# Sampled attention with score rows ordered by blocks of eight queries, each block on its own 20 context rows

## Chip, core and metric

One core of one Trainium2 chip runs the whole layer in one launch. The metric is the device time of that core in microseconds (us). All data are float32.

## What is computed

The layer has three stages: a sampled cross-attention over a context, a recurrent attention, and a layer of experts. Only the first one is changed. B is 64 sequences of 32 queries, D is 512, the context has 257 rows, and there are 16 heads of 32 features. Each query and head samples the context at 5 fractional positions.

```python
K = ctx @ Wk.T + bk;  V = ctx @ Wv.T + bv;  Qp = layernorm(x) @ Wq.T + bq
off = Qp @ Woff.T + boff                       # (B, 32 queries, 16 heads, 5)
loc = mod(arange(-3, 2) + off + query, 256)
ix  = ((loc / 256 * 2 - 1 + 1) * 257 - 1) / 2  # fractional row of the context
# rows i0 = floor(ix) and i0 + 1, weights w0 = 1 - dx and w1 = dx
sk = 0.5 * (w0 * K[i0] + w1 * K[i0 + 1]);  sv = 0.5 * (w0 * V[i0] + w1 * V[i0 + 1])
attn = softmax(Q . sk / sqrt(32)) over the 5 samples;  ctx = attn @ sv;  x = x + ctx @ Wo.T + bo
```

## The kernel before

The positions lie near the query, so only 44 rows of the context are worked on: rows 249 to 256 and 0 to 35 (`TAIL`, `HEAD`, `W`). `project_phase` computes the positions, tests that all of them fall in these rows (`bad`, `flag`), and `layer` then takes `attend_window_phase`; `attend_all_phase` is the other branch, for positions outside.

**Groups and pairs.** All phases go over 8 groups (`NG`) of 8 sequences (`BG`). In the window phase a group has 4 steps j (`PAIRS`) of two sequences. One step has U = 8 units: 2 sequences by 4 head groups. The 128 partitions of a unit are 4 heads by 32 queries (partition = head * 32 + query), its free dimension is the 44 rows.

**One step j of `attend_window_phase`:**
- POOL (GpSimd): `difference` (L528), row number minus position for 8 units, 5 samples and 44 rows, 1760 elements per partition. ACT (ScalarE): two passes over them (L531, L534) make the interpolation weights ("tent").
- PE (TensorE): `scores`, one product per unit of the keys with the block-diagonal queries `Qblk` (128 x 128) as stationary operand and 44 moving columns (L894). Each float32 product stands as two records in the trace.
- DVE (VectorE): `scores`, tent times scores (L539, 1760 elements), the sum over rows (L541), then maximum and subtraction; ACT takes the exponential; DVE `softmax` (L550 to L552).
- POOL: `weigh` (L556), tent times probability, 1760 elements. DVE: `weights`, the sum over the 5 samples in four additions of 8 x 44 elements (L566, L568 twice, L569), the last of which writes `A` (8 units, 64 columns each, columns 44 to 63 zero).
- PE: `turn` transposes A (L902); ACT copies it to `AT` (`turned`, L1008); PE: `context` multiplies it with V (16 records, L913); ACT copies the result out in four parts (L997).

**Per group besides:** PE `keys` (four parts e, L872) and `values` (four parts, L884), which read the context reordered by POOL (`reorder`, L774); DVE copies values (L804), ACT copies keys (L975). SP loads the next context and writes the queries straight into the diagonal blocks of `Qblk` with four transfers per group (L752).

**The order is written by hand.** `group` of PE has, for group t with n the next one: turn 0, values(n, 0), scores(t, 3), scores(n, 0), turn 1, context 0, values(n, 1), turn 2, context 1, scores(n, 1), values(n, 2), context 2, values(n, 3), turn 3, keys 0 to 2 of the group after n, scores(n, 2), keys 3, context 3. DVE has weights 0, softmax 1, scores 2, weights 1, values(n, 0), softmax 2, scores 3, weights 2, softmax 3, values(n, 1), scores(n, 0), values(n, 2), weights 3, softmax(n, 0), values(n, 3), scores(n, 1). POOL has, per j, `weigh` and then the `difference` two steps on, and `reorder` behind those of j = 1. In the last group PE also has two products of the stage that follows (`lead.y`, L626).

In `project_phase` PE makes Q (L446), transposes the next input (L438), and makes the offsets (L455); POOL moves them by head into `ix` with 16 copies (`by_head`, L351); DVE `positions` turns them into `ix` one group later.

In the recurrent stage `output` already multiplies with stationary operands of 32 columns, each writing 32 partitions of the result (L1713).

## Time and profile before

| what | us |
|---|---|
| median of three timed runs | 1205.34 |
| the three runs | 1199.72, 1205.34, 1205.91 |
| span of the profiled execution, which is the time the page gives of it | 1203.1 |
| PE, DVE, ACT, POOL busy in the span | 1057.0, 810.1, 494.7, 325.8 |
| window phase in the profile: first keys to last context | 124.6 to 482.0 |

The profile is of one execution. Columns with a start time are microseconds from the start of the span; the number behind the arrow in square brackets names what ended an idle time. PE's busy time counts overlapping records of a pipelined engine, so the pace is read from one start to the next. PEclk is the clock granted to TensorE as a share of 2.4 GHz.

### The profile page before, as it was taken

How to read it: one execution, taken by the hardware profiler on the slowest of the kernel's cores; microseconds unless marked ns; L12 is line 12 of the kernel's file. 1: busy time of each engine (PE TensorE's matmuls, PEld its weight loads, DVE VectorE, ACT ScalarE, POOL GpSimd, SP SyncE). 2: the span in 40 equal slices, each digit the busy share in tenths (PEclk: the TensorE clock that was granted, in tenths of full speed). 3: DMA queues.
4: the chain of work that ended last, by engine and by line, in shares of the span. 5: the costliest groups of instructions: out<-in, count | busy, mean ns of one | idle time of the engine just before them, and what ended most of it. 6: DMA issues, size and time to landing. Idle time of an engine off the chain costs nothing. (4 is left out here: it accounts for less than half of the span.)

```text
span 1203.1 us, 18611 instructions
## 1 busy us (share of the span) xinstructions
PE 1057.0 (88%) x6220; PEld 784.3 (65%) x6220; DVE 810.1 (67%) x1572; ACT 494.7 (41%) x954; POOL 325.8 (27%) x285
## 2 busy tenths in 40 slices
PE   5993899999999986779999989998999985965997
PEld 4883556666556654658787867877696874854443
DVE  4565386887888776457888867979688877632332
ACT  1221265776777675225353434444252524310110
POOL 0343475776677563200000000000000000011553
PEclk9997898999999976789999989999899988765999
DMA  4281410220121101000010101010010022136541
GB/s 153 88 337 60 83 42 1 60 59 26 33 59 35 45 8 52 21 35 1 1 53 1 54 3 54 1 54 2 2 54 1 19 106 104 55 127 245 166 142 55
DMA packets 59924, 75.12 MB, mean 62 GB/s; under 512 B 37758, under 2 KB 42302, under 8 KB 57792
## 3 DMA queue, kind: packets, MB, share of 16 engines
q1 hardware_dynamic: 52384, 53.05, 13.7%
q0 software_dynamic: 5152, 12.59, 3.3%
q10 hardware_dynamic: 2304, 8.39, 1.7%
q8 instruction: 49, 0.80, 0.3%
q14 instruction: 35, 0.29, 0.1%
HBM read 56.71 MB, written 22.81 MB: 66 GB/s over the span
## 5 line engine op out<-in xcount | busy, mean ns | idle before, releaser
L556 POOL TENSOR_TENSOR aw_wtent<-aw_tent,aw_e 128x1760 f32<-128x1760 f32 x32 | 100.7, 3146 | 114.1 <-DVE aw_e L552 114.1
L528 POOL TENSOR_TENSOR aw_tent<-all_const,all_ix 128x1760 f32<-128x1760 f32 x32 | 100.6, 3146 | 5.2 <-POOL aw_wtent L556 4.6
L997 ACT ACTIVATE aw_cT<-aw_psum_av 32x256 f32<-32x256 f32 x128 | 80.5, 629 | 37.0 <-PE aw_psum_av L913 35.8
L1348 POOL COPY fw_x<-fw_x 128x1024 f32<-128x1024 f32 x4 | 4.2, 1039 | 312.5 <-DMA xh_scr<-fw_x 312.5
L2166 PE MATMUL ex_psum_y<-ex_We,ex_gT 128*128 x184 | 84.8, 606 | 0.0
L539 DVE TENSOR_TENSOR aw_prod<-aw_tent,aw_psum_s 128x1760 f32<-128x1760 f32 x32 | 63.5, 1985 | 23.2 <-ACT aw_tent L534 16.7
L1651 PE MATMUL fw_psum_front<-all_even,all_aWq 128*128 128x256 f32 x256 | 64.4, 402 | 7.0 <-PEq L234 7.0
L531 ACT ACTIVATE aw_tent<-aw_tent 128x1760 f32<-128x1760 f32 x32 | 53.2, 1663 | 34.6 <-POOL aw_tent L528 34.6
L884 PE MATMUL ld_psum_kv<-all_xWv,aw_c 128*128 128x512 f32 x128 | 64.8, 653 | 0.0
L541 DVE TENSOR_REDUCE aw_s<-aw_prod 128x40 f32<-128x1760 f32 x32 | 63.6, 1986 | 1.1
L1651 PE MATMUL fw_psum_front<-all_even,all_aWk 128*128 128x256 f32 x256 | 60.4, 380 | 0.0
L1651 PE MATMUL fw_psum_front<-all_even,all_aWv 128*128 128x256 f32 x256 | 59.9, 382 | 0.0
L1651 PEld LDWEIGHTS fw_psum_front<-all_even,all_aWq 128*128 128x128 f32 x256 | 50.2, 201 | 14.9 <-issue 7.5
L884 PE MATMUL ld_psum_kv<-all_xWv,all_even 128*128 128x512 f32 x128 | 59.9, 613 | 0.0
L446 PE MATMUL pj_psum_q<-pj_hT,pj_Wq 128*128 128x256 f32 x256 | 59.3, 392 | 0.0
L804 DVE TENSOR_TENSOR aw_V<-ld_psum_kv,all_xbv 128x512 f32<-128x512 f32 x32 | 22.1, 691 | 54.6 <-PE ld_psum_kv L884 54.1
L2128 DVE TENSOR_TENSOR ex_res<-ex_psum_y,ex_xg 128x512 f32<-128x512 f32 x23 | 15.9, 692 | 63.1 <-PE ex_psum_y L2166 60.1
L1651 PE MATMUL fw_psum_front<-all_xWo,all_wide 128*128 128x512 f32 x112 | 57.0, 657 | 0.3 <-PEq L234 0.3
L2176 ACT ACTIVATE ex_gT<-ex_psum_t 128x512 f32<-128x512 f32 x23 | 13.7, 597 | 104.8 <-PE ex_psum_t L2152 104.8
L2166 PEld LDWEIGHTS ex_psum_y<-ex_We,ex_gT 128*128 128x128 f32 x184 | 34.1, 195 | 34.9 <-issue 34.9
L1651 PE MATMUL fw_psum_back<-all_aWo,fw_oT 128*128 128x512 f32 x128 | 56.3, 593 | 0.0
L446 PEld LDWEIGHTS pj_psum_q<-pj_hT,pj_Wq 128*128 128x128 f32 x256 | 49.8, 197 | 6.9
(283 smaller groups left out, 2406.6 us busy)
## 6 DMA issues: line engine op xcount, KB each, us to landing
ex_We<-expert SPq DMA_DIRECT2D x1, 8192.0 KB, 22.3
aw_craw<-ctx SPq DMA_DIRECT2D x8, 704.0 KB, 4.9
pj_x<-x_tok SPq DMA_DIRECT2D x8, 512.0 KB, 3.8
q_scr<-pj_QT ACTq DMA_DIRECT2D x8, 512.0 KB, 2.9
c_scr<-aw_cT ACTq DMA_DIRECT2D x8, 512.0 KB, 2.6
all_wide<-c_scr SPq DMA_DIRECT2D x8, 512.0 KB, 4.5
all_wide<-x_lb SPq DMA_DIRECT2D x8, 512.0 KB, 5.3
xh_scr<-fw_x SPq DMA_DIRECT2D x8, 512.0 KB, 3.6
```

The lines of the kernel that those rows point to most:

```text
L446: mm = nc.tensor.matmul(ps_q[:, e, :], Wq[:, c, e * P:(e + 1) * P], hT[t.p][:, c, :], start=(c == 0), stop=(c == KC - 1))
L528: return nc.gpsimd.tensor_tensor(self.tent[r][:], bc(rows, 1, self.nu * NK), bc(ix, 2, self.wr), ALU.subtract)
L531: return nc.scalar.activation(self.tent[r][:], self.tent[r][:], ACT.Abs)
L539: chain.link(nc.vector.tensor_tensor(self.prod[:].rearrange(v, k=NK), self.tent[r][:].rearrange(v, k=NK), bc(S, 2, NK), ALU.mult))
L541: chain.link(nc.vector.tensor_reduce(self.s[:].rearrange("p u k -> p (u k)"), self.prod[:], AX, ALU.add))
L556: return eng.tensor_tensor(self.wtent[:], self.tent[r][:], bc(self.e[:].rearrange("p u k -> p (u k)"), 2, self.wr), ALU.mult)
L804: nc.vector.tensor_tensor(V[t.p][:, j, :], ps_kv[:, j % 2, :], bv[:], ALU.add).then_inc(v_cp.sem, 1)
L884: mm = nc.tensor.matmul(ps_kv[:, j % 2, :], rows, Wv[:, c, :], start=(c == 0), stop=(c == KC - 1))
L997: mm = nc.scalar.activation(cT[t.p][rows].rearrange("p c (q b) -> p b c q", b=BG)[:, 2 * j:2 * j + 2], ps_av[rows, :, :, hq * L:(hq + 1) * ...
L1651: last = nc.tensor.matmul(ring.bank(fill)[:, 0:n], lhsT(c), rhs(c), start=(c == 0), stop=(c == KC - 1))
L2128: nc.vector.tensor_tensor(res[r % 2][:], ps_y[:, r % 2, :], xg[r % 4][:, 0, :], ALU.add).then_inc(res_done.sem, 1)
L2166: mm = nc.tensor.matmul(ps_y[:, r % 2, :], gT[r % 2][:, c, :], We[:, bass.ds(which, 1), c, :].rearrange("p o d -> p (o d)"), start=(c == 0 ...
```

## The change

The score rows are ordered by blocks: partition = block * 32 + head * 8 + query within the block, with four blocks of eight queries. Block i only samples rows 8 i to 8 i + 19 of the 44, so tent, product, weigh and the sums have 20 rows (`WQ`) in place of 44: 800 elements in place of 1760, 160 in place of 352. `scores` of PE has four products per unit, one per block, with 32 stationary and 20 moving columns. The last addition of the sum is split in four, one for each block of 32 partitions, since each block writes other columns of A. The transposes use a permutation matrix in place of the identity, which puts the rows back into the order of before.

The queries no longer come into `Qblk` by transfer: SP loads them whole into `Qraw`, and POOL places them with four copies of 32 partitions x 1024 elements (`spread`), behind `difference(n, 0)` at j = 2, two groups ahead; for the first two groups it does so ahead of the loop. In `project_phase` one product per group (`by_part`, 160 moving columns) permutes the positions, and two instructions of the test have other operands. The constants grow by 151 columns.

```diff
+QS = L // HQ
+WQ = W - (HQ - 1) * QS
...
+    part, head, q = p // L, p // QS % HQ, p % QS
+    c[:, CQ] = part * QS + q
+    c[:, CPERM:CPERM + P] = (head * L + part * QS + q)[:, None] == p[None, :]
+    low = part * QS - TAIL
+    c[:, CWIN:CWIN + WQ] = (low[:, None] + np.arange(WQ)[None, :]) % M
...
             def positions(t):
-                dve.wait_ge(off_done.sem, off_done.at(t.r, 1))
+                dve.wait_ge(ix_ps.sem, ix_ps.at(t.r, 1))
...
+            def by_part(t):
+
+                pe.wait_ge(off_done.sem, off_done.at(t.r, 1))
+                pe.wait_ge(slink.sem, slink.at(t.r - 1, 1))
+                rows = k["ix"][:, bass.ds(t.r * PAIRS, PAIRS)].rearrange("p u g v k -> p (u g v k)")
+                nc.tensor.matmul(ps_x[:, 0:PAIRS * KC * 2 * NK], k["perm"], rows, start=True, stop=True).then_inc(ix_ps.sem, 1)
...
                 mm.then_inc(q_done.sem, 1)
+                if has_prev:
+                    by_part(t.prev())
                 if not last:
                     transposes(t.next())
...
-        return nc.vector.tensor_tensor(self.A[:, :, 0:self.wr], self.acc, part[:, :, NK - 1, :], ALU.add)
+        for j in range(HQ):
+            rows = slice(j * L, (j + 1) * L)
+            last = nc.vector.tensor_tensor(self.A[rows, :, j * spread:j * spread + self.wr], self.acc[rows], part[rows, :, NK - 1, :], ALU.add)
+        return last
...
-        ip = Interpolation(m, U, W, 2, 64, m.ps("small", [P, 512]))
+        ip = Interpolation(m, U, WQ, 2, 64, m.ps("small", [P, 512]))
...
-                sp.wait_ge(s_ps.sem, s_ps.at(t.r - 1, 0))
-                for hq in range(HQ):
-                    rows = slice(hq * HD, (hq + 1) * HD)
-                    sp.dma_start(Qblk[t.p][rows, :, :, hq * L:(hq + 1) * L],
-                                 a["q_scr"][bass.ds(t.r, 1), rows].rearrange("o p k (b q) -> (o p) k b q", q=L)
-                                 ).then_inc(q_in[t.p].sem, 16)
+                sp.wait_ge(q_spread.sem, q_spread.at(t.r, 0))
+                sp.dma_start(Qraw[:], a["q_scr"][bass.ds(t.r, 1)].rearrange("o p k t -> (o p) k t")).then_inc(q_in.sem, 16)
...
+            def spread(t):
+                pool.wait_ge(q_in.sem, q_in.at(t.r, 16))
+                pool.wait_ge(s_ps.sem, s_ps.at(t.r - 1, 0))
+                m.settle(pool)
+                for hq in range(HQ):
+                    rows = slice(hq * HD, (hq + 1) * HD)
+                    copy = nc.gpsimd.tensor_copy(Qblk[t.p][rows].rearrange("p c b (j h q) -> p (c b) h j q", h=HQ, j=HQ)[:, :, hq],
+                                                 Qraw[rows].rearrange("p c (b j q) -> p (c b) j q", b=BG, j=HQ))
+                copy.then_inc(q_spread.sem, 1)
+                pool.wait_ge(q_spread.sem, q_spread.at(t.r, 1))
...
                     if j == 1 and runs(t, 2):
                         reorder(t.next().next())
-
+                    if j == 2 and runs(t, 2):
+                        pool.wait_ge(diff.sem, diff.at(t.next().r, 1))
+                        spread(t.next().next())
...
-                    mm = nc.tensor.matmul(ps_s[:, j % 2, u * W:(u + 1) * W], Qblk[t.p][:, g, b, :], KT[t.p][:, g, b, :],
-                                          start=True, stop=True)
+                    for part in range(HQ):
+                        rows, at = slice(part * L, (part + 1) * L), part * QS
+                        mm = nc.tensor.matmul(ps_s[rows, j % 2, u * WQ:(u + 1) * WQ], Qblk[t.p][:, g, b, rows],
+                                              KT[t.p][:, g, b, at:at + WQ], start=True, stop=True)
```

## Rows read from the trace of the kernel before

**Rows 1.** Stretches of the window phase: length, busy (instructions) of PE, PEld, DVE, ACT, POOL, then PEclk, DMA share, GB/s.

```profile
287.00:328.00 41.00, 39.44 (x222) 26.32 (x222) 32.64 (x49) 29.48 (x38) 29.78 (x10) 1.00 0.18 43
...
266.00:272.00 6.00, 6.00 (x17) 3.94 (x17) 3.37 (x4) 3.92 (x7) 4.61 (x2) 0.50 0.00 0
...
420.00:426.00 6.00, 6.00 (x22) 3.63 (x22) 5.79 (x9) 3.79 (x7) 3.69 (x2) 0.50 0.28 102
```

**Rows 2.** Waits of PE, 124 to 470 us: total, times, longest.

```profile
PE aw_psum_at L902 <- DVE aw_A L569: 18.2, 9, 4.2
```

**Rows 3.** PE in order of time, the fourth group: start, us, line.

```profile
291.53 0.66 PE L902 MATMUL aw_psum_at<-all_const,aw_A 128*128 128x128 f32 x4
...
295.46 1.88 PE L894 MATMUL aw_psum_s<-aw_K,aw_Qb 128*128 128x44 f32 x16
297.16 1.96 PE L894 MATMUL aw_psum_s<-aw_K,all_wide 128*128 128x44 f32 x16
...
300.60 3.70 PE L884 MATMUL ld_psum_kv<-all_xWv,all_even 128*128 128x512 f32 x8
...
305.87 0.66 PE L902 MATMUL aw_psum_at<-all_const,aw_A 128*128 128x128 f32 x4 [1.56 <-DVE aw_A L569]
...
317.59 0.60 PE L902 MATMUL aw_psum_at<-all_const,aw_A 128*128 128x128 f32 x4
...
330.47 0.66 PE L902 MATMUL aw_psum_at<-all_const,aw_A 128*128 128x128 f32 x4
```

**Rows 4.** PE in order of time: first turn, one wait, first turn of the seventh group.

```profile
165.04 0.60 PE L902 MATMUL aw_psum_at<-all_const,aw_A 128*128 128x128 f32 x4
...
263.58 0.66 PE L902 MATMUL aw_psum_at<-all_const,aw_A 128*128 128x128 f32 x4 [1.76 <-DVE aw_A L569]
...
411.79 0.66 PE L902 MATMUL aw_psum_at<-all_const,aw_A 128*128 128x128 f32 x4
```

**Rows 5.** Groups by line: count, busy us, mean ns, idle before and its releaser.

```profile
L556 POOL TENSOR_TENSOR aw_wtent<-aw_tent,aw_e 128x1760 f32<-128x1760 f32 x32 | 100.7, 3146 | 114.1 <-DVE aw_e L552 114.1
L541 DVE TENSOR_REDUCE aw_s<-aw_prod 128x40 f32<-128x1760 f32 x32 | 63.6, 1986 | 1.1
L534 ACT ACTIVATE aw_tent<-aw_tent 128x1760 f32<-128x1760 f32 x32 | 53.5, 1671 | 1.0
L568 DVE TENSOR_TENSOR aw_psum_small<-aw_psum_small,aw_wtent 128x352 f32<-128x352 f32 x64 | 34.1, 532 | 2.2
L368 DVE TENSOR_TENSOR pj_off<-pj_psum_o,pj_boff 128x160 f32<-128x160 f32 x6 | 1.9, 317 | 0.0
L997 ACT ACTIVATE aw_cT<-aw_psum_av 32x256 f32<-32x256 f32 x124 | 78.0, 629 | 35.5 <-PE aw_psum_av L913 34.4
```

**Rows 6.** PE in the recurrent stage: stationary operands of 32 columns, at both clocks.

```profile
626.43 1.08 PE L1713 MATMUL fw_psum_back<-fw_qk,fw_vt 128*32 128x128 f32 x32
627.45 2.00 PE L1651 MATMUL fw_psum_front<-all_even,all_aWv 128*128 128x256 f32 x8
...
1047.71 1.94 PE L1713 MATMUL fw_psum_back<-fw_qk,fw_vt 128*32 128x128 f32 x32
1049.57 1.72 PE L1728 MATMUL fw_psum_front<-all_const,all_wide 128*128 128x128 f32 x8
```

**Rows 7.** Copies of POOL, by line.

```profile
L774 POOL COPY aw_c<-aw_craw 128x1408 f32<-128x1408 f32 x4 | 11.9, 2981 | 2.3 <-DMA aw_craw<-ctx 2.3
L1348 POOL COPY fw_x<-fw_x 128x1024 f32<-128x1024 f32 x4 | 4.2, 1039 | 312.5 <-DMA xh_scr<-fw_x 312.5
```

**Rows 8.** PE in order of time, end of the window phase.

```profile
439.33 0.60 PE L902 MATMUL aw_psum_at<-all_const,aw_A 128*128 128x128 f32 x4
...
446.93 1.11 PE L902 MATMUL aw_psum_at<-all_const,aw_A 128*128 128x128 f32 x4 [4.19 <-DVE aw_A L569]
...
464.20 1.11 PE L902 MATMUL aw_psum_at<-all_const,aw_A 128*128 128x128 f32 x4 [2.65 <-DVE aw_A L569]
```

**Rows 9.** The offsets' product in the projection, 28 to 88 us, by line.

```profile
L455 PE MATMUL pj_psum_o<-pj_Woff,pj_QT 128*128 128x80 f32 x87 | 11.0, 279 | 4.6 <-ACT pj_QT L487 4.6
```

More of the change, by code:

```diff
@@ L61 @@
 CFIRST = CROW + TILES
-CN = CFIRST + P
+CPERM = CFIRST + P
+CWIN = CPERM + P
+CBAD = CWIN + WQ
+CN = CBAD + 3
 def shape_constants():
@@ L79, in shape_constants @@
     c[:, CREF:CREF + 2 * NK] = np.tile(np.arange(left, NK + left), 2)[None, :]
-    c[:, CQ] = p % L
+    part, head, q = p // L, p // QS % HQ, p % QS
[3 more added lines that the diff above has]
+    c[:, CWIN:CWIN + WQ] = (low[:, None] + np.arange(WQ)[None, :]) % M
+    wraps = low < 0
+    centre = np.where(wraps, (low + WQ - 1 + low + M) / 2, low + (WQ - 1) / 2)
+    reach = np.where(wraps, (M - WQ + 1) / 2 + 0.01, (WQ - 1) / 2 - 0.01)
+    side = np.where(wraps, -1.0, 1.0)
+    c[:, CBAD], c[:, CBAD + 1], c[:, CBAD + 2] = 2 * centre, side, side * (reach ** 2 - centre ** 2)
     c[:, CONE] = 1.0
@@ L302, in project_phase @@
         ps_l = m.ps("l", [P, 512])
+        ps_x = m.ps("x", [P, 512])
         x_in = [m.count(f"x_in{p}", 16) for p in range(2)]
@@ L391, in positions @@
                 step.link(nc.vector.tensor_scalar(ix, ix, -1.0, 0.5, ALU.add, ALU.mult))
-                step.link(nc.vector.tensor_scalar(t0[:], ix, float(M - TAIL), None, ALU.is_lt))
-                step.link(nc.vector.scalar_tensor_tensor(t0[:], ix, float(HEAD - 1), t0[:], ALU.is_ge, ALU.mult))
+                out = [k["const"][:, CBAD + n:CBAD + n + 1] for n in range(3)]
+                step.link(nc.vector.scalar_tensor_tensor(t0[:], ix, out[0], ix, ALU.subtract, ALU.mult))
+                step.link(nc.vector.tensor_scalar(t0[:], t0[:], out[1], out[2], ALU.mult, ALU.is_ge))
                 step.close()
@@ L439, in transposes, with group @@
                 last.then_inc(tr_done.sem, 1)
-            def group(t, last):
+            def by_part(t):
[3 more added lines that the diff above has]
+                nc.tensor.matmul(ps_x[:, 0:PAIRS * KC * 2 * NK], k["perm"], rows, start=True, stop=True).then_inc(ix_ps.sem, 1)
+            def group(t, last, has_prev=True):
                 pe.wait_ge(hT_done.sem, hT_done.at(t.r, TT))
@@ L464, in _ @@
                              start=True, stop=True).then_inc(len_ps.sem, 1)
-            rounds(pe, NG, group)
+            group(Round(0, 0), False, False)
+            rounds(pe, NG, group, 1)
+            by_part(Round((NG - 1) // 2, (NG - 1) % 2))
             pe.wait_ge(bad_done.sem, bad_done.at(NG, 1))
@@ L561, in dve_sum, with dve_sum_chain @@
         return nc.vector.tensor_reduce(self.A[:, :, 0:self.wr], self.wtent[:].rearrange("p (u k) m -> p u m k", k=NK), AX, ALU.add)
-    def dve_sum_chain(self, nc, chain):
+    def dve_sum_chain(self, nc, chain, spread):
         part = self.wtent[:].rearrange("p (u k) m -> p u k m", k=NK)
@@ L718, in attend_window_phase @@
         Qblk = [k["wide"][:].rearrange("p (c b n) -> p c b n", c=KC, b=BG), m.sb("Qb1", [P, KC, BG, P])]
+        Qraw = m.sb("Qr", [P, KC, GT])
         KT, V = [m.sb(f"K{p}", [P, KC, BG, W]) for p in two], [m.sb(f"V{p}", [P, PAIRS, D]) for p in two]
@@ L726, in attend_window_phase @@
         c_in = m.count("c_in", 16)
-        q_in = [m.count(f"q_in{p}", 16 * HQ) for p in two]
+        q_in, q_spread = m.count("q_in", 16), m.count("q_spread")
         c_out = [m.count(f"c_out{p}", 16) for p in two]
@@ L792, in group @@
                         reorder(t.next().next())
+                    if j == 2 and runs(t, 2):
+                        pool.wait_ge(diff.sem, diff.at(t.next().r, 1))
+                        spread(t.next().next())
+            spread(Round(0, 0))
             difference(Round(0, 0), 0)
@@ L796, in _ @@
             reorder(Round(0, 1))
+            pool.wait_ge(cw_done.sem, cw_done.at(1, 1))
+            spread(Round(0, 1))
             rounds(pool, NG, group)
```

24 lines of the change are left out of this document (13 added, 11 removed).

## Prediction

> **What bounds the kernel now.** I began with the page's parts 1 and 2: PE is busy for 1057 of 1203 us, nearly twice what any engine but DVE is. The busy stretches then tell about the one phase that changes [rows 1]: from 287 to 328 us PE works for 39.4 of 41 us, DVE for 32.6, POOL for 29.8, ACT for 29.5. So PE is nearly the limit, and the three engines from which the change takes work mostly have slack. What they can give back is what PE waits for them, plus what their lateness costs in clock. The waits [rows 2] say the first: 18.2 us, in nine waits, all for A, the end of the chain POOL, ACT, DVE. 4.19 and 2.65 us of it stand in the last group [rows 8], with 0.16 more; the other 11.2 us are six waits ahead of turn 2, one per group.
>
> PE in order of time [rows 3] gives the length of a group: 330.47 - 291.53 = 38.94 us, and without its wait of 1.56 us 37.38. Six groups, from the first turn 0 to that of the seventh group [rows 4], take 411.79 - 165.04 = 246.75 us; six of 37.38 would be 224.3. The 22.5 us between are 11.2 of waits and 11.3 of a lower clock: at 266 to 272 us, soon after the wait of 1.76 us at 263.58, the granted clock is 0.50 (1.2 GHz) [rows 1, 4]. I found four such stretches between 165 and 440 us, of 7 to 9 us. Three came with a wait of 1.6 to 3.0 us just before, the fourth (420 to 426) with none, behind two blocks of scores.
>
> **Prices of the shorter vector work.** DVE: 1760 elements take 1.986 us and 160 take 0.317 [rows 5]; on that line 800 take 0.98, so L539 and L541 together give back 2.0 us per step. Additions over 352 elements take 0.53 [rows 5], over 160 0.32; three become cheaper by 0.6, and the last becomes four of 0.32, 0.75 more. A pass of ACT over 1760 elements takes 1.67; in proportion 0.76 for 800, above which lies some fixed time: 0.85. POOL: 3.15 in proportion is 1.43, and no case for more than 3.15; I take 1.5, as both have the same form. Per step DVE loses 1.9 us, POOL 3.3, ACT 1.6.
>
> Is A then in time for turn 2? In a group without its wait, turn 2 comes 305.87 - 1.56 - 291.53 = 12.8 us after turn 0 [rows 3]. Its last input on DVE is scores(t, 3), whose product PE ends about 5.8 us after turn 0; then DVE needs 2 x 0.98 + 0.5 for scores and 2.3 for `weights` 2, and has A at 10.6. POOL's `weigh` 2 was due by about 7. So the wait goes, with 2 us to spare. Next in line is ACT: turn 2 also needs AT of step 1, behind context 0, whose end is at 300.60. ACT needs 4 x 0.629 for the four copies [rows 5] and 0.6 for AT, 3.1 us; values(n, 1) covers 3.4 [rows 3]. It just fits, so I charge nothing; uncovered it would be some tenths per group.
>
> So: **six groups -22.5 us** if the clock stays up; **the seventh**, 439.33 - 411.79 = 27.54 to its turn 3 [rows 4, 8], against 317.59 - 291.53 - 1.56 = 24.5 in the fourth group [rows 3]: **-3.0**.
>
> **The tail.** With no products ahead to cover it, the last group follows the vector chain: 439.33 to 464.20, 24.9 us from turn 3 of the seventh group to turn 2 of the last [rows 8]. After: values 0.7, scores 2.5, sum 2.3 bring turn 0 at 5.6 (now 7.6); from there PE's own work is longer than DVE's: scores 1.9, `lead.y` 0 4.9 at the low clock, turn and context 1.7, `lead.y` 1 3.7 (all read between these rows in the same view), turn 2 at 18.3. What follows (ACT's copies, the norm, the table) is as long as before. **-6.6.**
>
> **Scores on PE, the cost.** Now a block of 16 records takes 297.16 - 295.46 = 1.70 us [rows 3], 0.106 per record. It becomes 64 records of 32 stationary and 20 moving columns. The nearest row is L1713 [rows 6], the same stationary form with 128 moving columns: 32 records in 627.45 - 626.43 = 1.02 us, 0.032 each. At that pace 64 take 2.04 us: the upper end, +0.34. For less speaks that the engine is also fed fewer columns, and that part of the 1.02 may be fixed (entering and leaving the narrow form); if only the load of the stationary columns counted, a quarter of 0.106 each, 64 take 1.70, and I put the lower end at 1.6. I take 1.9, nearer the row: 32 x 0.2 = **+6.4**.
>
> The Trainium skill speaks against this part: by TensorEngine Tiling, section Instruction Overhead, a product of one column lasts as long as one of 60, and a tiling factor should not be taken from a dimension that is already small. By its some 60 cycles at 2.4 GHz, 25 ns, the block is estimated at 1.6 us; the row with its 0.032 lies above that, and the sum would be 9.6 us lower.
>
> **POOL's new copies.** `spread` stands between `difference`(n, 0) and `weigh` 3. The page has two kinds of copy [rows 7]: 1024 contiguous elements in 1.04 us, 1408 strided ones in 2.98, 0.0021 us per element. Four copies of 1024 then take 4.2 to 8.7 us, and since the destination has pieces of 8 elements I take 8. POOL reaches it about 8.3 us after turn 0; `weigh` 3 then ends at 18. DVE's `weights` 3 stands behind values(n, 2), which PE gives at 20. So up to 10 us are hidden, all of it here. `difference`(n, 1), queued behind, feeds scores at 24. Ahead of the loop, the first spread runs under the 12 us of first keys, the second under values. The wait on `Qraw` on SP costs nothing, since loads run a group ahead. Transfers in small pieces go; nothing waited for them. **0**, to +0.3 at the start for 0.5 MB beside the first context.
>
> **Projection.** `by_part` is one product of 160 columns, about 0.3 us, after Q. PE idles for 4.6 us in 5.5 groups, 0.85 per group, ahead of L455, for ACT [rows 9]; that hides it. Its wait for POOL's copies is over by then, by some 0.7 us; behind it are the transposes, for which DVE's norm has slack. Only the last group has no cover: copies, then product, then positions: +0.8. Positions has as many instructions as before. **+1.1** with the start.
>
> **Clock.** The fourth stretch began behind blocks of scores, which stay, so I leave one or two stretches in eight groups. A group with one took 3.5 us more: 1.5 x 3.5 = **+5.2**.
>
> **Sum.** 1203.1 - 22.5 - 3.0 - 6.6 + 6.4 + 1.1 + 5.2 = 1183.7. The median of the runs is 2.2 above the profiled span, so 1186 us. What tells a change from none is 0.5%, 6 us.
>
> **Rivals.**
> - *All goes well* (0.10): no slow stretch, scores at 1.7. 1186 - 5.2 - 6.4 = 1174. For it: most waits go, and three of four stretches had one before them. Against: the fourth.
> - *The clock falls in each group* (0.12): one of the four stretches began right behind two blocks of scores with no wait [rows 1], and these blocks are what changes. 8 x 3.5 = 28 in place of 5.2: 1209, no change. Half as often it is 1195. Against: L1713 and its neighbours run at full clock.
> - *Narrow records cost the same as a record at low clock* (0.10), the slower side: at 1.2 GHz L1713 takes (1049.57 - 1047.71) / 32 = 0.058 [rows 6]. If the engine's feed of instructions, not the array, is the limit for a run of 128 instructions (64 loads, 64 products; L1713 shows a run of 64 only), a block takes 3.7 us, +2.0, and 32 blocks 64 us where I have 6.4: 1244. It decides from 42 ns per record on (2.7 us a block, 1.0 more, times 32): there the whole gain is gone. The Trainium skill has such a rule (TensorE: Matmul & The Clock Gate, Back-to-back issue gap): with hardware decode off the sequencer spends 62 ns per product, which would make an estimated 4.0 us of the block. The row of 0.032 speaks against it.
> - *POOL is too slow* (0.05): with copies of 4.3 us each, 17.3 in all, `weights` 3 is late by 7 us in six groups: about 1225.
> - *The other branch is taken*: the test is narrower. From the reference's inputs, the positions of the four blocks lie within -4.9 to 8.8, 3.0 to 16.8, 11.2 to 24.8 and 19.3 to 33.0, and the limits are -8 to 11, 0 to 19, 8 to 27 and 16 to 35. Excluded.
>
> **How the numbers follow.** The forecast has 0.60 (1178 to 1195), the rest (0.03) is scattered. Faster by over 0.5%: 0.60 + 0.10 + the milder half of the clock case = 0.76. Within 0.5%: 0.11. Slower: 0.13. The range 1170 to 1206 takes in both ends of the scores' price and the clock case up to seven stretches; the narrow records and POOL stay out.
>
> **What the profile would show.** PE's waits for A in the loop gone; a group of PE about 38 us; L894 64 records in 1.9 us start to start; L541 near 0.98 us; POOL's copies near 2 us each and `weigh` 3 done before values(n, 2) is copied; turn 2 of the last group some 18 us after the turn before the group. The prediction is wrong if a block of scores takes over 2.7 us, if the clock drops in each group, or if a new wait stands ahead of scores(n, 0) or turn 3.

## The result, and the profile after

Over four runs the changed kernel took 1138.99 us at the median (1136.24 to 1142.5), the kernel before 1205.2 beside it: a ratio of 0.9458, 95% interval 0.9413 to 0.9504, so 66 us or 5.4% faster. I had said 1186 us, 1170 to 1206. The direction was right, the size was not: the time lies 31 us below the range.

The profiled execution spans 1134.3 us against 1203.1. Waits of PE in the window phase and what follows directly, 130 to 432 us, where before had [rows 2] (total, times, longest):

```profile
PE aw_psum_at L950 <- DVE aw_A L602: 6.9, 8, 3.2
...
PE ld_psum_kv L918 <- ACT aw_K L1023: 1.7, 1, 1.7
```

The waits for A are 6.9 us instead of 18.2: 3.2 of them in the last group, the rest in tenths ahead of turn 2. The second row is new: at the start, the second copy of the keys on ScalarE stands behind the first tent, which now waits for GpSimd's first `spread`. Stretches of the phase, with the columns of [rows 1]:

```profile
205.00:246.00 41.00, 40.25 (x474) 23.79 (x477) 31.03 (x76) 26.66 (x45) 25.96 (x19) 1.00 0.15 45
...
287.00:328.00 41.00, 40.56 (x427) 24.22 (x426) 29.88 (x76) 24.05 (x42) 22.45 (x15) 1.00 0.14 43
...
390.00:409.00 19.00, 15.77 (x193) 9.28 (x191) 16.82 (x43) 10.67 (x18) 7.34 (x5) 0.82 0.07 28
```

PE is still the engine with no slack, and from 130 to 394 us, past turn 3 of the seventh group, the granted clock is 1.00 without a break; before had four stretches at the lower level (0.50) on the way to the same turn, at 439 us. The group that answers to [rows 3], PE in order of time (start, us):

```profile
296.25 0.74 PE L942 MATMUL aw_psum_s<-aw_K,all_wide 128*32 128x20 f32 x64
296.93 2.63 PE L918 MATMUL ld_psum_kv<-aw_c,all_xWk 128*128 128x352 f32 x8
299.49 1.16 PE L961 MATMUL aw_psum_av<-aw_AT,aw_V 44*128 44x128 f32 x16
300.58 0.66 PE L950 MATMUL aw_psum_at<-all_const,aw_A 128*128 128x128 f32 x4
...
311.84 0.66 PE L950 MATMUL aw_psum_at<-all_const,aw_A 128*128 128x128 f32 x4 [0.41 <-DVE aw_A L602]
...
334.42 0.66 PE L950 MATMUL aw_psum_at<-all_const,aw_A 128*128 128x128 f32 x4
```

Here is the surprise: a block of scores is 64 records and takes 296.93 - 296.25 = 0.68 us (0.67 in most blocks), 10.5 ns per record. Before it was 1.70; I had put 1.9. A group, from turn 0 to turn 0, is 334.42 - 300.58 = 33.84 us instead of 38.94. The vector work, by line (count, busy us, mean ns, idle before):

```profile
L559 POOL TENSOR_TENSOR aw_tent<-all_const,all_ix 128x800 f32<-128x800 f32 x32 | 50.5, 1579 | 5.2 <-POOL aw_wtent L587 4.6
L572 DVE TENSOR_REDUCE aw_s<-aw_prod 128x40 f32<-128x800 f32 x32 | 31.6, 986 | 1.1
L565 ACT ACTIVATE aw_tent<-aw_tent 128x800 f32<-128x800 f32 x32 | 27.9, 871 | 1.0
L599 DVE TENSOR_TENSOR aw_psum_small<-aw_psum_small,aw_wtent 128x160 f32<-128x160 f32 x64 | 21.3, 332 | 2.2
L602 DVE TENSOR_TENSOR aw_A<-aw_psum_small,aw_wtent 32x160 f32<-32x160 f32 x128 | 41.0, 321 | 2.4
```

And where the 68.8 us between the two spans went, by marks of PE read in both traces (turns, first product of the recurrent stage):

| Stretch | before | after | difference |
|---|---|---|---|
| up to the first keys | 124.57 | 125.42 | +0.85 |
| first keys to first turn | 40.47 | 39.02 | -1.45 (three blocks of scores -3.1, the new wait +1.70) |
| six groups | 246.75 | 203.92 | -42.8 (24 blocks of scores -24.7, the rest -18.1) |
| seventh group to its turn 3 | 27.54 | 21.76 | -5.8 (four blocks -4.1) |
| to turn 2 of the last group | 24.87 | 18.40 | -6.5 (one block -1.0) |
| to the recurrent stage | 24.79 | 23.37 | -1.4 |
| recurrent stage and experts | 714.1 | 702.4 | -11.7 |

The last line is not of the change's making by its code: no line of the program of that stretch differs. So three things need an explanation: the price of a narrow record, the clock, and those 11.7 us.

### The profile page after: what moved, and what is told of

It is laid out like the page before. It is cut to its first block and busy times, and to the rows that moved or that the text cites. A ratio compares the mean times of both kernels' runs of the same rounds, so it can differ in the third digit from the quotient of the medians.

```text
span 1134.3 us, 21819 instructions
## 1 busy us (share of the span) xinstructions
PE 1004.2 (89%) x7772; PEld 732.6 (65%) x7772; DVE 749.9 (66%) x1668; ACT 442.6 (39%) x954; POOL 255.1 (22%) x317
## 5 line engine op out<-in xcount | busy, mean ns | idle before, releaser
L587 POOL TENSOR_TENSOR aw_wtent<-aw_tent,aw_e 128x800 f32<-128x800 f32 x32 | 49.4, 1544 | 126.0 <-DVE aw_e L583 124.3
L1700 PEld LDWEIGHTS fw_psum_front<-all_even,all_aWq 128*128 128x128 f32 x256 | 49.4, 198 | 14.6 <-issue 7.5
L930 PE MATMUL ld_psum_kv<-all_xWv,aw_c 128*128 128x512 f32 x128 | 58.8, 602 | 0.0
L1700 PE MATMUL fw_psum_front<-all_xWo,all_wide 128*128 128x512 f32 x112 | 54.5, 632 | 0.3 <-PEq L250 0.3
L1700 PEld LDWEIGHTS fw_psum_front<-all_even,all_aWv 128*128 128x128 f32 x256 | 47.6, 190 | 7.2 <-issue 1.4
L1938 ACT ACTIVATE fw_at<-fw_at,fw_atop 128x128 f32<-128x128 f32 x128 | 49.5, 388 | 6.8 <-DVE fw_atop L1540 6.7
L918 PE MATMUL ld_psum_kv<-all_even,all_xWk 128*128 128x352 f32 x128 | 41.4, 478 | 12.1 <-POOL aw_A L795 10.4
L559 POOL TENSOR_TENSOR aw_tent<-all_const,all_ix 128x800 f32<-128x800 f32 x32 | 50.5, 1579 | 5.2 <-POOL aw_wtent L587 4.6
```

The costliest lines, as they stand in the source:

```text
L559: return nc.gpsimd.tensor_tensor(self.tent[r][:], bc(rows, 1, self.nu * NK), bc(ix, 2, self.wr), ALU.subtract)
L587: return eng.tensor_tensor(self.wtent[:], self.tent[r][:], bc(self.e[:].rearrange("p u k -> p (u k)"), 2, self.wr), ALU.mult)
L918: mm = nc.tensor.matmul(ps_kv[:, e % 2, 0:W * BG], Wk[:, c, e * P:(e + 1) * P], cw[t.p][:, c, :, 0:W], start=(c == 0), stop=(c == KC - 1))
L930: mm = nc.tensor.matmul(ps_kv[:, j % 2, :], rows, Wv[:, c, :], start=(c == 0), stop=(c == KC - 1))
L1700: last = nc.tensor.matmul(ring.bank(fill)[:, 0:n], lhsT(c), rhs(c), start=(c == 0), stop=(c == KC - 1))
L1938: mm = nc.scalar.activation(at[:, n // KC, n % KC, :], at[:, n // KC, n % KC, :], ACT.Exp, bias=atop[:, n:n + 1], scale=ATT_SCALE, accum_o ...
```

## The experiments

They go by their labels, of which the numbers are not all used; g repeats three kernels on one chip. Ratios are to the kernel before, run beside each. The edits are shown shortened.

### e1 and e3: only the scores' products, in the kernel before

```
-   nc.tensor.matmul(ps_s[:, j % 2, u * W:(u + 1) * W], Qblk[t.p][:, g, b, :], KT[t.p][:, g, b, :], ...)
+   for part in range(4):            # e3: range(2)
+       rows = slice(part * (P // 4), (part + 1) * (P // 4))
+       nc.tensor.matmul(ps_s[rows, j % 2, u * W:(u + 1) * W], Qblk[t.p][:, g, b, rows], KT[t.p][:, g, b, :], ...)
```

> The kernel before, only that scores makes four products of 32 stationary columns per unit in place of one of 128; all 44 rows stay, and so does every other instruction. Theory: the four column tiles load and multiply side by side, so a block of 64 records takes 64 x max(0.0267 for the load of 32 columns, 0.0367 for 44 moving columns) / 4 + 0.2 = 0.8 us in place of 1.70. PE loses 0.9 x 32 = 29 us of work, but DVE, POOL and ACT keep theirs (about 31 to 33 us of DVE per group), so part comes back as waits for A: 1180 to 1195 us in all. Rival of the prediction (0.027 to 0.032 us per record): a block takes 1.7 to 2.0 us and the time is 1205 to 1215. Rival that the whole gain is the vector work: 1205.

> The kernel before, only that scores makes two products of 64 stationary columns per unit. Theory of tiles side by side: a block of 32 records takes 32 x 0.0533 / 2 + 0.2 = 1.05 us. If loads did not overlap between tiles it would stay at 32 x 0.0533 = 1.7 us. In all 1185 to 1197 us by the theory, 1205 by the other.

e1 took 1206.12 us (ratio 0.9993, 0.9969 to 1.0017), e3 1209.06 (1.0028, 0.9994 to 1.0062). e1's PE in order of time, then its waits for A, then one stretch of it with the columns of [rows 1]:

```profile
325.04 0.83 PE L896 MATMUL aw_psum_s<-aw_K,all_wide 128*32 128x44 f32 x64
325.81 2.63 PE L872 MATMUL ld_psum_kv<-aw_c,all_xWk 128*128 128x352 f32 x8
```

```profile
PE aw_psum_at L904 <- DVE aw_A L569: 39.9, 11, 5.0
```

```profile
302.00:312.00 10.00, 8.46 (x91) 5.50 (x92) 6.99 (x11) 7.27 (x9) 6.29 (x2) 0.66 0.00 0
```

The block takes 0.77 us with 44 moving columns and 1.06 in halves, both as expected, while the times were not. PE won 30 us of work in e1 and gave all of it back: its waits for A rose from 18.2 to 39.9 us, and a stretch like the last row (granted clock 0.66 over 10 us) comes with a wait now in every group. So e1's time is that of the rivals, though the reason of the first of them, a block as long as before, is refuted. In the kernel before the vector chain was close behind PE, so a faster PE alone is worth nothing.

### e2: the changed kernel with one wide product

```
-   for part in range(HQ): ... ps_s[rows, ...], Qblk[..., rows], KT[t.p][:, g, b, at:at + WQ]
+   nc.tensor.matmul(ps_s[:, j % 2, u * WQ:(u + 1) * WQ], Qblk[t.p][:, g, b, :], KT[t.p][:, g, b, 0:WQ], ...)
```

All rows get the scores of the first 20 context rows, so those of the other three quarters of the rows are not the reference's.

> The changed kernel, only that scores makes one product per unit again, 128 stationary and 20 moving columns, all from rows 0 to 19 (three of the four blocks therefore get the scores of other rows; the amount of work elsewhere is that of the changed kernel). Theory: a block is 16 records bound by the load of 128 columns, 16 x 0.106 = 1.70 us in place of 0.67, on an engine that is the limit: 32 x 1.03 = 33 us more, less the 3 us that PE now waits for A: 1139 + 30 = 1169 us. Rival, that the gain is the vector work and not PE's: 1139 to 1145.

1182.88 us, ratio 0.9797 (0.975 to 0.9843), which is 14 us above the 1169 expected and far from the rival. What the window phase gains is read at the first product of the recurrent stage, in the kernel before, e2 and the changed kernel:

```profile
488.99 6.43 PE L1651 MATMUL fw_psum_front<-all_even,all_aWq 128*128 128x256 f32 x16 [7.00 <-PEq L234]
...
477.46 5.62 PE L1698 MATMUL fw_psum_front<-all_even,all_aWq 128*128 128x256 f32 x16 [7.02 <-PEq L250]
...
431.89 5.72 PE L1700 MATMUL fw_psum_front<-all_even,all_aWq 128*128 128x256 f32 x16 [7.01 <-PEq L250]
```

The vector part of the change alone is worth 11.5 us there, and the narrow products on top of it 45.6, though they are worth nothing without it (e1). Most of the other half of what e2 gains lies in the recurrent stage, treated below. A block takes 1.70 us again (211.79 to 213.49); PE in order of time, then the stretch around it:

```profile
211.79 1.86 PE L940 MATMUL aw_psum_s<-aw_K,aw_Qb 128*128 128x20 f32 x16
213.49 2.09 PE L940 MATMUL aw_psum_s<-aw_K,all_wide 128*128 128x20 f32 x16
215.42 1.09 PE L948 MATMUL aw_psum_at<-all_const,aw_A 128*128 128x128 f32 x4
```

```profile
214.00:222.00 8.00, 8.00 (x38) 5.41 (x37) 4.59 (x12) 3.37 (x7) 6.84 (x6) 0.57 0.00 0
```

PE does not wait here, it is busy 8.00 of 8.00 us, and still the clock drops at the end of the second of two blocks and the turn behind it runs at half pace. It happens in every group (seven stretches between 174 and 420 us), without a wait of PE for A ahead of any, and a group takes 248.27 - 207.86 = 40.4 us by its turns. So the rival "the clock falls in each group", to which I gave 0.12, is what a wide product of 20 columns does; the narrow form took it away.

### e8: the same narrow records in one column tile

```
-   nc.tensor.matmul(ps_s[rows, j % 2, ...], Qblk[t.p][:, g, b, rows], KT[t.p][:, g, b, at:at + WQ], ...)
+   nc.tensor.matmul(ps_s[0:L, j % 2, ...], Qblk[t.p][:, g, b, rows], KT[t.p][:, g, b, at:at + WQ], ...)
```

> The changed kernel with all four narrow products of a slice writing the score rows 0 to 31, one after the other, instead of rows 0 to 31, 32 to 63, 64 to 95 and 96 to 127: the same number of narrow records with the same weights and the same 20 moving columns, but all in one column tile of the array. Rows 32 to 127 of the scores keep what one wide product wrote into them at the start, so the weights of attention are not the reference's. Theory A (narrow records are cheap only because four column tiles load and multiply side by side): a block of 64 records takes 1.7 to 1.8 us as the wide one does, and the time comes to that of the kernel with the wide product, 1170 to 1185 us. Rival B (a load of 32 columns and a product of 20 are cheap by themselves): the block stays at 0.67 us and the time at 1136 to 1142 us.

1178.29 us, ratio 0.9767 (0.9735 to 0.98), inside theory A's range, while the block is longer than its 1.7 to 1.8 us. PE in order of time, then one stretch:

```profile
291.77 2.20 PE L945 MATMUL aw_psum_s<-aw_K,aw_Qb 128*32 128x20 f32 x64
293.82 2.18 PE L945 MATMUL aw_psum_s<-aw_K,all_wide 128*32 128x20 f32 x64
295.93 0.66 PE L953 MATMUL aw_psum_at<-all_const,aw_A 128*128 128x128 f32 x4
```

```profile
287.00:328.00 41.00, 41.00 (x423) 27.22 (x420) 24.18 (x62) 23.29 (x40) 19.33 (x13) 1.00 0.13 44
```

The same loads and products, written to score rows 0 to 31 instead of to four blocks of 32, take 293.82 - 291.77 = 2.05 us, 32.0 ns per record instead of 10.5. So a narrow record is not cheap by itself; the four column tiles work side by side. Besides the tile, the four products of a unit here also write the same place one after the other; e6 below also writes every place a second time, after the three products beside it, and its added records take 8.4 ns each, which speaks against that as the cost. The stretch helps with e2: its block is 0.35 us longer than e2's and yet the kernel is 4.6 us faster, since the clock stays at 1.00 from 138 to 434 us (a group is 274.33 - 235.49 = 38.84 us), and neither kernel waits for A in the loop. The clock's share in e2 is thus 40.4 - (38.84 - 4 x 0.35) = 3.0 us in that group, 2.7 in the mean of six.

### e5, e6, e9, e10: more narrow records, and what they run into

e5 cuts the context product by heads and copies the compact result at once:

```
+   if u == 0: nc.tensor.matmul(ps_av[:, b, g, :], V[t.p][rows, j, g * P:(g + 1) * P], AT[rows, g, :], ...)
+   for hq in range(HQ):
+       own = slice(hq * HD, (hq + 1) * HD)
+       nc.tensor.matmul(ps_av[own, b, g, 0:L], V[t.p][rows, j, g * P + hq * HD:g * P + (hq + 1) * HD], AT[rows, g, own], ...)
-   for hq in range(HQ): nc.scalar.activation(cT[t.p][rows]..., ps_av[rows, :, :, hq * L:(hq + 1) * L], ACT.Copy)
+   nc.scalar.activation(cT[t.p][:]..., ps_av[:, :, :, 0:L], ACT.Copy)
```

> The changed kernel, with the product of the context rows cut as the scores are: each head's own 32 columns of V against its own 32 columns of the turned weights, so that the result is compact (32 columns for each head and slice instead of 128 of which a quarter is used). Four copies of 32x256 on ScalarE (0.627 us each in the changed kernel) become one of 128x256 (estimate 0.43 to 0.63 us); 16 records of 1.16 us a block become 64 narrow ones behind one wide product. Theory A (narrow records on four column tiles go side by side, 64 of them in about 0.63 us, and ScalarE's copies are what still makes turn 2 late): a context block takes 0.75 to 0.85 us, ScalarE is relieved of 1.9 us a block, the waits for A (6.9 us in all) fall to 2 to 3 us, and the time is 1120 to 1130 us. Rival B (ScalarE is off the path): only the 0.35 us of each of 32 blocks are won, 1126 to 1130 us, and the waits for A stay at about 7 us. Rival C (the narrow products of 44 weight rows are not side by side): a block takes 1.7 us or more, and the time is 1145 to 1160 us.

e6 issues every product of the scores twice (`for u in [u for u in range(U) for _ in range(2)]`):

> The changed kernel with each narrow product of the scores issued twice; the second writes the same values to the same place. Theory A (64 narrow records cost 0.2 us and 0.0073 us each, since four go side by side): a block of 128 records takes 1.15 us against 0.67, PE is the bound and the clock stays up, so 32 blocks cost 15 us: 1150 to 1157 us. Rival B (what is added falls into PE's waits for A, 6.9 us in all): 1143 to 1150 us. Rival C (more time in narrow products lets the granted clock fall in the loop, as the slower wide product does in the changed kernel with one wide product): low-clock stretches between 130 and 390 us in most groups, 1160 to 1175 us.

e6 missed every range given, and e5 lies in rival C's, but not for its reason. e5 took 1158.88 us (ratio 0.9621, 0.9577 to 0.9665), 20 us slower than the changed kernel, although the one copy takes 639 ns for four of 627; e6 took 1190.08 (0.9878, 0.9838 to 0.9917). Its context block takes 1.10 us, not rival C's 1.7, but it is not shorter than the changed kernel's 1.09 either: the wide product kept at its head takes 0.41 us, the 64 narrow records 0.69.

```profile
207.27 0.49 PE L962 MATMUL aw_psum_av<-aw_AT,aw_V 44*128 44x128 f32 x2
207.68 0.76 PE L966 MATMUL aw_psum_av<-aw_AT,aw_V 44*32 44x32 f32 x64
208.37 1.98 PE L930 MATMUL ld_psum_kv<-all_xWv,all_even 128*128 128x512 f32 x4
```

The added block in e6 cost 1.21 - 0.67 = 0.54 us, 17 us in all; the other 34 are something else. PE of e6, then of e5:

```profile
290.67 1.28 PE L942 MATMUL aw_psum_s<-aw_K,aw_Qb 128*32 128x20 f32 x128
291.88 0.91 PE L942 MATMUL aw_psum_s<-aw_K,all_wide 128*32 128x20 f32 x84
295.08 0.83 PE L942 MATMUL aw_psum_s<-aw_K,all_wide 128*32 128x20 f32 x44 [2.30 <-issue]
```

```profile
240.72 1.11 PE L950 MATMUL aw_psum_at<-all_const,aw_A 128*128 128x128 f32 x4 [3.90 <-issue]
...
250.81 0.33 PE L966 MATMUL aw_psum_av<-aw_AT,aw_V 44*32 44x32 f32 x24 [1.00 <-issue]
...
318.27 1.11 PE L950 MATMUL aw_psum_at<-all_const,aw_A 128*128 128x128 f32 x4 [3.66 <-issue]
...
328.82 0.33 PE L966 MATMUL aw_psum_av<-aw_AT,aw_V 44*32 44x32 f32 x24 [0.99 <-issue]
```

PE stops in the middle of a block, where the trace shows nothing that it waits for. The pauses come back at the same place of the code one iteration (two groups) later: 318.27 - 240.72 = 77.6 us, 328.82 - 250.81 = 78.0. In all they are 16.3 us in e5 and 21.6 in e6, none in the changed kernel, and stretches at a lower clock stand at them or behind (316 to 324 us at 0.57 in e5). The page's row of the queue that loads instructions (transfers, MB) counts with them. The next two vary the number of records: e9 has the narrow context with the wide scores, e10 the narrow context in one block of four.

> The changed kernel with the scores as one wide product of rows 0 to 19 (as in the second experiment, so scores of the other three blocks are wrong) and the context rows narrow (as in the fifth). An iteration of the loop (two groups) then holds 816 records of products, against 800 in the changed kernel, 1200 in the fifth experiment and 1312 in the sixth. Theory A (PE's pauses put down to issue, 16.3 us in the fifth and 21.6 us in the sixth experiment and none in the changed kernel, come from a loop with too many instructions, which are fetched again in each iteration): no such pause in the loop, some 50 transfers in the instruction queue, and the kernel is 11 us (0.35 us a block) faster than with the wide context: 1168 to 1176 us. Rival B (the narrow product of the context rows makes the pauses by itself): pauses of more than 5 us in all in the loop and 1180 us or more.

> The changed kernel with the narrow context product in one of a group's four blocks alone (the second, whose four copies stand ahead of the copy that turn 2 needs), and GpSimd's first difference ahead of the first spread in the prologue. 900 records of products in an iteration. Theory A (the instructions still fit, ScalarE's copies make turn 2 late): no pauses for issue in the loop, PE's waits for A fall from 6.9 to 3 to 4 us, the prologue is 1.5 us shorter, the block 0.35 us shorter eight times: 1129 to 1135 us. Rival B (900 records are too many): pauses for issue come back, more than 53 transfers in the instruction queue, low-clock stretches behind them: 1141 to 1155 us. Rival C (turn 2 waits on VectorE, whatever ScalarE does): 1134 to 1138 us.

e9: 1175.44 us (0.9762, 0.974 to 0.9784), 7 us under e2, where 11 were expected for a shorter block that is not shorter; what the 7 us are was not looked into. e10, which also has the prologue of e11: 1142.96 us (0.9494, 0.9475 to 0.9514), with 7.7 us of pauses. Its waits for A stay at 7.2 us, which says nothing on ScalarE: the copies that I joined feed AT of step 2, while turn 2 needs AT of step 1, behind the copies of the first block. The queue in e9, then in e10:

```profile
q8 instruction: 53, 0.87, 0.3%
```

```profile
q8 instruction: 75, 1.23, 0.5%
```

| Kernel | records of products in an iteration | instruction transfers | PE's pauses in the loop, us |
|---|---|---|---|
| before | 416 | 49 | 0 |
| e1 | 800 | 55 | 0 |
| after, e8 | 800 | 53 | 0 |
| e9 | 816 | 53 | 0.7 |
| e10 | 900 | 75 | 7.7 |
| e5 | 1200 | 81 | 16.3 |
| e6 | 1312 | 85 | 21.6 |

A longer program needs more transfers even if each instruction is loaded once: 384 records more (before to e1) are 6 more. The step from 816 to 900 records adds 22, and with it come the pauses. So up to 816 the loop's instructions are loaded once, but for little; from 900 on some are loaded again, and PE stands still. That the pauses are the wait for these transfers follows from their coming together, not from a row that links the two. A transfer is 0.87 MB / 53 = 16 KB. The Trainium skill, Runtime: NRT & Kernel Launch, section Instruction fetch mechanics, says that instructions come in blocks of 16 KiB (256 of them), that TensorE has room for 128 KiB or 2048, and that a taken branch whose target isn't in the current 2-page window stalls until it has been fetched. The trace agrees with the size of the block. With a load to each product the step lies between 1632 and 1800 instructions, without those for waits and the loop, which no run here counts. So a loop of more than six blocks was held, and where that differs from a window of two the measurement decides. The changed kernel stands just below that step.

### e11: the prologue

```
-   spread(Round(0, 0)); difference(Round(0, 0), 0)
+   difference(Round(0, 0), 0); pool.wait_ge(diff.sem, diff.at(0, 1)); spread(Round(0, 0))
```

> The changed kernel with GpSimd's first difference ahead of the first spread in the prologue, and nothing else. PE's 1.70 us wait for the second copy of the keys (133.78 us, put down to ScalarE, which stands behind the tent that waits for GpSimd's difference) goes. Theory A: 1.5 us less, 1135 to 1140 us. Rival B (the first scores then wait for the spread, which comes 1.6 us later): no change, 1137 to 1142 us.

1135.94 us (0.9434, 0.9412 to 0.9455). The 1.70 us wait is gone and the first scores do not wait for `spread`. Run again beside the changed kernel, five rounds on one chip:

> The changed kernel once more, for comparison on one chip: 1137 to 1141 us.

> The changed kernel with the first difference ahead of the first spread, once more. Theory A: 1.5 to 3 us under the changed kernel on this chip. Rival B: within 1 us of it.

g1: 1141.35 us (0.9459, 0.9432 to 0.9486). g2: 1133.98 (0.9411, 0.9387 to 0.9435), the fastest kernel here, and 7.4 us under g1 where theory A had 1.5 to 3. The first keys to the first turn take 37.3 us in g2 and 39.0 in g1, so 1.7 us are the edit's. The remaining 5.7 between the medians are not shown to be: the traces also differ by 3.1 us in the wait at the entry of the recurrent stage (10.11 us in g1, 7.00 in g2, 7.01 in the first trace of the changed kernel), by 3.2 us in that stage, at a return of its loop, and by 0.9 us in the last group. The first two vary between runs of one program.

### e7, e12, f1 to f4, g3: the 11 us of the recurrent stage

From the first to the last product with aWk this stage took 463.6 us before and 452.8 after, 465.5 and 463.7 in e1 and e3, 453.1 in e2. Its output product gives a mark in each group; before, then after:

```profile
660.55 7.03 PE L1651 MATMUL fw_psum_back<-all_aWo,fw_oT 128*128 128x512 f32 x16
...
730.86 4.46 PE L1651 MATMUL fw_psum_back<-all_aWo,fw_oT 128*128 128x512 f32 x10
```

```profile
602.39 7.03 PE L1700 MATMUL fw_psum_back<-all_aWo,fw_oT 128*128 128x512 f32 x16
...
666.75 3.60 PE L1700 MATMUL fw_psum_back<-all_aWo,fw_oT 128*128 128x512 f32 x8
```

In every kernel the interval inside an iteration is 62.5 us. The one that holds the loop's return (where the loop's last instruction jumps back to its first) is 730.86 - 660.55 = 70.3 before and 666.75 - 602.39 = 64.4 after, and there are two of them. Beside it, before has pauses on PE that the trace puts down to issue:

```profile
PE fw_psum_back L1644 <- issue: 7.2, 3, 2.7
```

I lengthened the programs of VectorE (e7), of ScalarE and GpSimd (e12), and of PE, ahead of that loop:

```
e7:   for n in range(48): nc.vector.memset(pad[:, n:n + 1], 0.0)
e12:  48 activations of one column on ScalarE, 48 memsets of one column on GpSimd
f, g3: for _ in range(16): nc.tensor.matmul(back.ps[:, 3, 0:4], k["ident"], k["const"][:, 0:4], ...)    # f2, f4: 32
```

> The kernel before, with 48 writes of one element in each partition put into VectorE's program ahead of the recurrent stage, as many instructions as the longer sum of the weights adds to VectorE's program ahead of it (3 in each of 16 blocks of code). Nothing else differs. In the changed kernel the recurrent stage, of which the change touches nothing, takes 452.8 us from its first to its last product with aWk, before 463.6; with the wide product put back 453.1. Theory A (the stage goes faster because VectorE's program lies elsewhere, and PE's pauses at the loop's return, put down to issue, go): about 453 us for the stage, 1192 to 1198 us in all. Rival B (it comes from something else: PE's program, GpSimd's, or the tables' place): 463 us for the stage, 1204 to 1210 us in all.

> The kernel before, with 48 instructions of one element in each partition put into ScalarE's program and 48 into GpSimd's ahead of the recurrent loop. Theory A (the recurrent stage of the changed kernel is 10.8 us shorter because the programs of ScalarE or GpSimd lie elsewhere): 453 to 457 us from the first to the last product with aWk, and fewer than 5 us of PE's pauses for issue. Rival B (it comes from something else): 463 us and about 5 us of pauses.

> The changed kernel with 16 more products of 4 columns each, whose results nobody reads, ahead of the recurrent stage's first group on PE; they cost about 3 us themselves. Theory A (the interval of the recurrent stage that holds the loop's return depends on where PE's program lies): it leaves 64 to 66 us and comes to 67 us or more, with pauses for issue. Rival B (PE's place doesn't matter): 64.4 to 66 us as in the changed kernel.

> As the run before it with 32 more products, about 6 us themselves. Theory A: the interval with the loop's return leaves 64 to 66 us in this run or the one before it. Rival B: it stays at 64.4 to 66 us in both.

> The kernel before with 16 more products of 4 columns ahead of the recurrent stage's first group on PE. Theory A: the interval with the loop's return (70.3 us before) falls to 64 to 68 us in this run or the next, and PE's pauses for issue (7.2 us) fall with it. Rival B: it stays at 70 to 72 us in both.

> As the run before it with 32 more products. Theory A: 64 to 68 us in this run or the one before it. Rival B: 70 to 72 us in both.

> The kernel before with 16 unused products ahead of the recurrent loop, once more with rounds. Theory A (their place takes 10 to 11 us off the two loop returns, and they cost 7 us themselves, of which the profile of the single run shows part hidden): 1196 to 1201 us, a ratio of 0.992 to 0.997 to the kernel before. Rival B (the single run was a chance value): 1205 to 1213 us.

The times of e12 and f1 to f4 are of single executions.

| Kernel | intervals with the return, us | aWk, first to last | PE's pauses for issue | time, us |
|---|---|---|---|---|
| before | 70.3, 70.4 | 463.6 | 7.2 | 1205 |
| e7 (before, VectorE +48) | 70.0, 70.3 | 462.8 | 5.1 | 1208.62 |
| e12 (before, ScalarE and GpSimd +48) | 70.4, 70.3 | 465.1 | 5.4 | 1199.8 |
| f3 (before, PE +16) | 64.2, 66.0 | 452.7 | 0 | 1197.19 |
| g3 (f3 again) | 64.2, 65.8 | 452.9 | 0 | 1201.96 |
| f4 (before, PE +32) | 66.4, 67.3 | 456.6 | 2.4 | 1210.02 |
| after | 64.4, 65.9 | 452.8 | 0 | 1138.99 |
| g1 (after again) | 66.1, 67.4 | 456.1 | 0 | 1141.35 |
| f1 (after, PE +16) | 65.9, 67.7 | 456.2 | 0 | 1150.67 |
| f2 (after, PE +32) | 64.3, 66.1 | 453.3 | 2.1 | 1151.24 |

The mark of f3, for the interval of 64.2:

```profile
662.91 7.03 PE L1651 MATMUL fw_psum_back<-all_aWo,fw_oT 128*128 128x512 f32 x16
...
727.14 5.32 PE L1651 MATMUL fw_psum_back<-all_aWo,fw_oT 128*128 128x512 f32 x12
```

Theory A holds for the kernel before: 16 products that nobody reads take 10.9 us off the recurrent stage (10.7 in g3), though they cost 7.0 us themselves (0.44 each); by g3 the whole kernel is 0.34% faster for it (0.9966, 0.9944 to 0.9988). All twelve kernels built on the changed one, among them those with one wide product, lie between 64 and 68 us; the five built on the one before without such products (before, e1, e3, e7, e12) lie at 70 to 72. So the likely source of the changed kernel's 10.8 us is where PE's program came to lie. A shift in time is the weaker rival: the twelve enter the stage between 430 and 481 us and stay in one class. The queue's transfers fit too: 49 in the kernel before, e7 and e12, but 47 in f3 and g3, whose programs are longer, and in e2; 55 in e1, but 53 in the changed kernel with as many records in the loop. That is two fewer, for two returns; f4 (49) and f2 (56), with short returns and one pause each, don't fit this count. For the changed kernel itself theory A is not shown, as f1's 65.9 and 67.7 are no more than g1's, and nothing done to it brought the 70 us back.

Two questions stay open. e1 and e3 have longer PE programs than before too and kept 70 to 72 us, so some shifts help and others don't, and I have no rule for which. And the same program varies by 3.3 us in this stage between runs (after and g1).

## Why the prediction missed

By its own steps, against the spans:

- **Scores on PE, the step that failed.** Put at 1.9 us per block, +6.4 in all; it is 0.67, 32 x (0.67 - 1.70) = -33.0. That is 39.4 of the 49.4 us between the span that I forecast (1183.7) and the 1134.3 measured. I took the row of L1713 [rows 6] as the price of the narrow form: 0.032 us per record. With 20 moving columns the same form takes 10.5 ns, with 44 it takes 12. So it was most likely the 128 columns that set the row's pace; as an estimate, eight records of 512 columns take 3.5 us, a record of 128 then 0.11 and a quarter of it 0.028. My lower end, 1.6 us, came from adding the quarter loads up one behind the other (1.70), and e8 shows such a pace in one column tile only (2.05 us). The row could not tell the two apart, since e8's records in one tile take 32 ns as well, but the bound below should have been the quarter of a load divided by four tiles: the loads are 0.106 / 4 = 26.5 ns each, and 64 of them on four tiles 0.42 us.
- The Trainium skill had the mechanism: TensorE: Matmul & The Clock Gate, section Why this matters for your kernels, says of products of few stationary columns that outputs at partitions 0, 32, 64 and 96 land in different column groups and run at the same time. The trace agrees: 0.67 us for the block so, 2.05 with all outputs at partition 0. The section I weighed instead, Instruction Overhead of TensorEngine Tiling (Array Packing) in the Trainium skill, counts a product of one column like one of 60, an estimated 25 ns; the trace has 10.5 ns per record, and the measurement decides.
- **Six groups, the seventh, the tail.** -22.5, -3.0 and -6.6; without the blocks of scores it is -18.1, -1.7 and -5.5. Of the 4.4 us missing in the first, 3.2 are waits ahead of turn 2, which I had said would go "with 2 us to spare". The chain was nearly as forecast, with A at 311.8 - 300.6 = 11.2 us after turn 0 instead of 10.6. But turn 2 was due at 10.9, not 12.8, since the two blocks of scores ahead of it had become 1.03 us shorter each; I had not carried the price of scores over into this margin. With the longer blocks of e2 and e8 no such wait is left. Of the 0.6 us by which A was later than forecast, part is VectorE's wait for ScalarE's tent, which stands behind four copies of the context:

```profile
306.76 0.99 DVE L570 TENSOR_TENSOR aw_prod<-aw_tent,aw_psum_s 128x800 f32<-128x800 f32 x1 [0.77 <-ACT aw_tent L565]
...
310.46 1.32 DVE L602 TENSOR_TENSOR aw_A<-aw_psum_small,aw_wtent 32x160 f32<-32x160 f32 x4
```

In e5, where the copies are one, waits of 0.6 us ahead of turn 2 stay, so more than ScalarE's copies is in it; how much isn't settled, since e5's pauses hide some.
- **Clock.** I left +5.2 for one or two stretches; there was none up to 394 us. My doubt was sound (e2: about 3 us in each group, with no wait), but it belongs to wide products of 20 columns, not to these.
- **Prices of the vector work.** 0.98, 0.85, 0.32 and 1.5 us against 0.986, 0.871, 0.332 and 0.321, and 1.58: right. The first of the four additions (L597) takes more, 0.565 us in the mean.
- **POOL's new copies.** 8 us per `spread` predicted, four copies of 1033 ns measured, the pace of contiguous elements in spite of pieces of 8. It was hidden in the loop, as said. In the prologue it was not: +1.70, which I had ruled out ("runs under the 12 us of first keys"), since I followed `spread` to the scores and not to the difference queued behind it.
- **Projection.** +1.1 predicted for it and the start, +0.85 measured.
- **After the phase** I had nothing; it is -11.7, of which 10.8 lie in the recurrent stage, at its loop's returns and in pauses, and 1 is spread over the rest. f3 and g3 show that 16 unused products ahead of that loop are enough to make as much in the kernel before.

Sum: -33.0 - 25.3 + 0.85 + 1.65 (prologue) - 1.4 - 11.7 = -68.9, to rounding the 68.8 of the spans.

Of the rivals, narrow records as dear as a record at low clock (0.058 us each) were off by a factor of five, and it was the rival that should have had a twin on the other side.

## What to carry to other kernels

Cutting a product into four of 32 stationary columns that write four different blocks of 32 partitions can be worth more than the columns saved: the block became 2.2 times faster with its 44 moving columns kept (e1), 2.5 with 20; if all four write the same block it is a loss. Alone it brought nothing (e1), since the engines behind PE had no slack; with their work cut as well it brought 45.6 us over e2, of which 33 are the blocks and the rest mostly the clock that stayed up. It holds only as long as the loop's instructions still fit: count PE's records in an iteration, and look at the transfers of the instruction queue and at pauses put down to issue before blaming the product. And a margin on another engine is to be taken against the new, shorter time of the bounding one. A gain of 1% in a stage that was not edited is worth looking for at its loop's return.

## What the runs showed of the hardware

- 64 records of 128x32 by 128x20 in four column tiles take 0.67 us, 128 of them 1.21; with 44 moving columns 64 take 0.77; in one column tile 2.05. The Trainium skill (TensorE: Matmul & The Clock Gate, section The mechanism of Part 3) lets a load overlap products in flight only where the row group differs. Here all four tiles share their rows, and yet a load, by an estimate 26.5 ns as a quarter of the wide record, and its product come every 10.5 ns; the measurement decides.
- The granted clock fell to the lower level in each group of e2 with PE busy 8.00 of 8.00 us, and not once in e8 between 138 and 434 us, with PE busy 41.00 of 41.00 in the stretch shown. In the loop they differ in the form of the scores' products alone (16 wide records or 64 narrow ones in one column tile). What in it counts was not separated.
- With a loop of 900 product records on PE the instruction queue makes 75 transfers and PE pauses for 0.2 to 3.0 us in the middle of its work, 7.7 us in all; with one of 816 it makes 53, and the pauses are 0.7 us in all.
- GpSimd copies 1024 elements in pieces of 8 in 1033 ns, as fast as contiguous ones [rows 7].
